# Attention in a transformer layer: where the small jobs stand among the score rounds, and the order of stores and loads in the prologue

### Which function is being tuned?

```python
x = L0_attn_x                                   # (8, 512, 256), float32
h = _layernorm(x)
qkv = h @ w_qkv
q, k, v = heads(jnp.split(qkv, 3, axis=-1))     # 16 heads of 16
q = q * cos + rotate_half(q) * sin              # "rotation"
k = k * cos + rotate_half(k) * sin
dots = jnp.einsum('bhid,bhjd->bhij', q, k) * hd ** (-0.5)
attn = softmax(dots, axis=-1)
out = jnp.einsum('bhij,bhjd->bhid', attn, v)
x = x + _layernorm(out @ w_out + b_out)
x = x + _layernorm(ffn(_layernorm(x)))
```

### What does the change do?

- `A_JOBS`: the two `turn` jobs of the first pair of groups (J = 0) join the first jobs, which take the banks `misc` and `av` in turn.
- `FIRST` and `STEADY`: nearly all jobs move to other rounds; an entry now also says how many groups ahead it works. Besides `m` in round 3 and `n` in round 5, rounds 1 and 7 of every group get a job. The first `xt`, `qk` jobs of sequence 1 stand ahead of the first natural tile or near it.
- `vector_engine`: `normalise`, which reads the bank after an `n` job, stands ahead of `row_max` in its round.
- `gpsimd_engine`: a rotation is split into its products (`rotated`) and its sum (`rope_add`), and the split of the maxima stands between these two.
- `sync_engine`: in the prologue sequence 1 of the input is loaded alone; both kinds (q and k) of J are stored before either is placed; sequences 2 to 7 are loaded behind the places of J = 0. In the loop stores and places follow the new rounds.

```diff
-        for b in range(1, B):
-            sp.dma_start(X[:, b * QT:(b + 1) * QT, :], x_v[...]).then_inc(x_rest, 16)
+        sp.dma_start(X[:, QT:2 * QT, :], x_v[:, QT:2 * QT, :]).then_inc(x_second, 16)
...
         for J in range(2):
             for kind in range(2):
                 store(J, kind)
+            for kind in range(2):
                 place(J, kind)
+            if J == 0:
+                for b in range(2, B):
+                    sp.dma_start(X[:, b * QT:(b + 1) * QT, :], x_v[...]).then_inc(x_rest, 16)
...
-    A_JOBS = [("xt", 0), ("xt", 1), ("qk", 0), ("qk", 1), ("qk", 2), ("v", 0), ("qk", 3), ("v", 1)]
-    FIRST = {(-5, 1): ("turn", 0, 0), (-5, 4): ("turn", 0, 1), (-5, 6): ("turn", 1, 0), (-4, 0): ("turn", 1, 1),
-             (-2, 2): ("xt", 1, 0), (-2, 4): ("xt", 1, 1), (-2, 6): ("qk", 1, 0), (-1, 0): ("qk", 1, 1),
-             (-1, 4): ("qk", 1, 2), (-1, 6): ("qk", 1, 3), ...}
-    STEADY = {(0, 0): ("turn", 1), (0, 1): ("v", 0), (0, 2): ("v", 1), (0, 4): ("xt", 0), (0, 6): ("xt", 1),
-              (1, 1): ("qk", 0), (1, 6): ("qk", 1), (2, 0): ("qk", 2), (2, 4): ("qk", 3),
-              (3, 1): ("turn", 0), (3, 4): ("turn", 0), (3, 6): ("turn", 1)}
+    A_JOBS = [("xt", 0), ("xt", 1), ("qk", 0), ("qk", 1), ("qk", 2), ("v", 0), ("qk", 3), ("v", 1), ("turn", 0), ("turn", 1)]
+    FIRST = {(-2, 5): ("turn", 1, 0), (-1, 0): ("turn", 1, 1)}
+    STEADY = {(0, 0): ("v", 4, 0), (0, 1): ("turn", 4, 1), (0, 2): ("v", 4, 1), (0, 4): ("xt", 8, 0), (0, 7): ("xt", 8, 1),
+              (1, 1): ("turn", 3, 2), (1, 7): ("turn", 3, 3), (2, 1): ("qk", 6, 0), (2, 4): ("qk", 6, 1), (2, 7): ("qk", 6, 2),
+              (3, 1): ("qk", 5, 3), (3, 7): ("turn", 5, 0)}
...
+            if before and before[0] == "n":
+                normalise(before[1])
             if natural_at(G, r):
                 row_max(*natural_at(G, r))
-            if before and before[0] == "n":
-                normalise(before[1])
...
+        for G in range(-2, NGT):
+            b = (G + 6) // NG
+            if G % NG == 3 and b < B:
+                rotated(b, 2)
+            if 0 <= G + 1 < NGT:
                 max_split(G + 1)
+            if G % NG == 2 and b < B:
+                for t in range(2):
+                    rotated(b, t)
+                    rope_add(b, t)
+            if G % NG == 3 and b < B:
+                rope_add(b, 2)
+                rotated(b, 3)
+                rope_add(b, 3)
```

More of the change, by code:

```diff
@@ L81, in attention @@
     held = sem("held")
-    zero_done, filled, x_first, x_rest, w_loaded, tables = (
-        sem(x) for x in "zero_done filled x_first x_rest w_loaded tables".split())
+    zero_done, filled, x_first, x_second, x_rest, w_loaded, tables = (
+        sem(x) for x in "zero_done filled x_first x_second x_rest w_loaded tables".split())
     w_hi_done, w_split, consts, rows_set, ones_v, stats_done, aggr_done = (
@@ L116, in av_at @@
         return (Ga, kt) if 0 <= Ga < NGT else None
-    A_JOBS = [("xt", 0), ("xt", 1), ("qk", 0), ("qk", 1), ("qk", 2), ("v", 0), ("qk", 3), ("v", 1)]
-    FIRST = {(-5, 1): ("turn", 0, 0), (-5, 4): ("turn", 0, 1), (-5, 6): ("turn", 1, 0), (-4, 0): ("turn", 1, 1),
[4 rows of a table removed]
-             (3, 2): ("turn", 4, 0)}
-    STEADY = {(0, 0): ("turn", 1), (0, 1): ("v", 0), (0, 2): ("v", 1), (0, 4): ("xt", 0), (0, 6): ("xt", 1),
-              (1, 1): ("qk", 0), (1, 6): ("qk", 1), (2, 0): ("qk", 2), (2, 4): ("qk", 3),
-              (3, 1): ("turn", 0), (3, 4): ("turn", 0), (3, 6): ("turn", 1)}
+    A_JOBS = [("xt", 0), ("xt", 1), ("qk", 0), ("qk", 1), ("qk", 2), ("v", 0), ("qk", 3), ("v", 1), ("turn", 0), ("turn", 1)]
[3 more added lines that the diff above has]
+              (3, 1): ("qk", 5, 3), (3, 7): ("turn", 5, 0)}
     def misc_at(G, r):
@@ L138, in misc_at @@
             return None
[L139 to L144, removed]
+        what, ahead, n = STEADY[G % NG, r]
+        b = (G + ahead) // NG
+        if not 1 <= b < B:
+            return None
+        return (what, 2 * b + n // 2, n % 2) if what == "turn" else (what, b, n)
     MISC = [(G, r, misc_at(G, r)) for G, r in ROUNDS if misc_at(G, r)] + [(NGT, 1, ("n", NGT - 1, 0))]
@@ L171, in norm_at @@
         b = (G + 9) // NG
-        return 2 if G == 0 else b if G % NG == 3 and 3 <= b < B else None
+        return b if G % NG == 3 and 2 <= b < B else None
     def sync_engine(sp):
@@ L179, in sync_engine @@
         sp.dma_start(sin[:, :, :], sin_in.rearrange("(t p) d -> p t d", p=P)).then_inc(tables, 16)
-        for b in range(1, B):
-            sp.dma_start(X[:, b * QT:(b + 1) * QT, :], x_v[:, b * QT:(b + 1) * QT, :]).then_inc(x_rest, 16)
+        sp.dma_start(X[:, QT:2 * QT, :], x_v[:, QT:2 * QT, :]).then_inc(x_second, 16)
         fill = rows_in.rearrange("(n s p) d -> n p s d", n=FILLS, p=P)
@@ L216, in sync_engine @@
                 store(J, kind)
+            for kind in range(2):
                 place(J, kind)
+            if J == 0:
+                for b in range(2, B):
+                    sp.dma_start(X[:, b * QT:(b + 1) * QT, :], x_v[:, b * QT:(b + 1) * QT, :]).then_inc(x_rest, 16)
         for G in range(-1, NGT):
[L219 to L236, removed]
+            turn, b = G % NG, (G + NG) // NG
+            if turn == 0 and 1 <= b < B:
+                store(2 * b, 0)
+                store(2 * b, 1)
+            if turn == 1 and 1 <= b < B:
+                store(2 * b + 1, 0)
+            if turn == 2 and 1 <= b < B:
+                store(2 * b + 1, 1)
+                place(2 * b + 1, 0)
             if 0 <= G + 1 < NGT:
                 place_maxima(G + 1)
-            if loading:
-                place(J, 1)
+            if turn == 2 and 1 <= b < B:
+                place(2 * b + 1, 1)
+            if turn == 0 and 1 <= b < B:
+                place(2 * b, 0)
+                place(2 * b, 1)
             if 0 <= G < FILLS:
@@ L259, in row_scale, with rotated @@
             nc.gpsimd.tensor_tensor(rstd[:, :], vareps[:, :], halves[:, :], ALU.pow).then_inc(rstd_done, 1)
-        def rope(b, t, elsewhere=2):
+        def rotated(b, t):
             n = b * QT + t
@@ L270, in rope, with rope_add @@
             rope_products(nc.gpsimd, t, rope_a, rope_b, rope_part)
+        def rope_add(b, t, elsewhere=2):
+            n = b * QT + t
             pool.wait_ge(rope_part, (n - elsewhere) * 3 + 3)
@@ L287, in gpsimd_engine @@
         for t in (0, 2):
-            rope(0, t, t // 2)
+            rotated(0, t)
+            rope_add(0, t, t // 2)
         row_scale(1)
[L290 to L294, removed]
-                max_split(G + 1)
+        for G in range(-2, NGT):
[3 more added lines that the diff above has]
+            if 0 <= G + 1 < NGT:
+                max_split(G + 1)
+            if G % NG == 2 and b < B:
[6 more added lines that the diff above has]
+                rope_add(b, 3)
             if norm_at(G) is not None:
                 row_scale(norm_at(G))
[L298 to L305, removed]
     def scalar_engine(act):
@@ L324, in a_job, with turned_high @@
                                bank[:, :].rearrange("p (h d) -> p h d", d=HD)).then_inc(v_done, 1)
+        def turned_high(J, kind, bank=misc):
+            act.wait_ge(turn_ps, J * 2 + kind + 1)
+            if J > 0:
+                act.wait_ge(stored[kind], 32 * J)
+            nc.scalar.copy(turned_hi[kind][:, :], bank[:, :]).then_inc(high_done, 1)
         def misc_job(what, Gm, p):
             if what == "turn":
[L328 to L331, removed]
+                turned_high(Gm, p)
             elif what == "m":
@@ L351, in scalar_engine @@
         for job, (what, n) in enumerate(A_JOBS):
-            a_job(0, what, n, (misc, av)[job % 2])
+            if what == "turn":
+                turned_high(0, n, (misc, av)[job % 2])
+            else:
+                a_job(0, what, n, (misc, av)[job % 2])
         for G, r in ROUNDS:
@@ L395, in xt_low, with turned_low @@
                                     ALU.subtract).then_inc(xtl_done, 1)
-        def turned_low(J, kind):
+        def turned_low(J, kind, bank=misc):
             dve.wait_ge(high_done, J * 2 + kind + 1)
-            nc.vector.tensor_tensor(turned_lo[kind][:, :], misc[:, :], turned_hi[kind][:, :].bitcast(F32),
+            nc.vector.tensor_tensor(turned_lo[kind][:, :], bank[:, :], turned_hi[kind][:, :].bitcast(F32),
                                     ALU.subtract).then_inc(low_done, 1)
@@ L433, in vector_engine @@
             xt_low(0, c, (misc, av)[c])
-        dve.wait_ge(x_rest, 16 * (B - 1))
+        dve.wait_ge(x_second, 16)
         for t in range(QT):
@@ L447, in vector_engine @@
             dve.sem_inc(qk_done, 1)
+        for kind in range(2):
+            turned_low(0, kind, (misc, av)[kind])
+        for t in range(QT):
+            norm_apply(1, t)
         for G, r in ROUNDS + TAIL:
@@ L456, in vector_engine @@
                 turned_low(*before[1:])
+            if before and before[0] == "n":
```

(27 more changed lines are left out.)

### What does the profiler show before the change?

The page is one execution under the profiler, slowest core; times in us unless marked ns, Lnnn a source line. Parts: engine busy times, 40 slices in busy tenths (PEclk is TensorE's granted clock), DMA queues, the critical chain, the costliest instruction groups (busy, mean ns, idle before and its releaser), DMA issues. The chain is left out here.

```text
span 1123.2 us, 16887 instructions
## 1 busy us (share of the span) xinstructions
PE 862.6 (77%) x4978; PEld 541.6 (48%) x4979; DVE 684.8 (61%) x1338; ACT 595.7 (53%) x1271; POOL 358.2 (32%) x431
## 2 busy tenths in 40 slices
PE   4277889889898888989885667529955999968781
PEld 3143433434344334443333566417844887857671
DVE  4367676866758686668832788763311666626775
ACT  2126656666666666667773666423311677744442
POOL 4150604214051231400000544306672111134883
PEclk9579999999999999999996887658986999979896
DMA  9636453544626344344001121002222455421443
GB/s 231 134 61 152 95 141 77 132 102 98 152 57 161 84 111 101 58 117 71 5 2 46 52 62 51 17 3 80 85 103 80 141 178 166 161 89 57 126 122 112
DMA packets 69666, 108.79 MB, mean 97 GB/s; under 512 B 9826, under 2 KB 39010, under 8 KB 69602
## 3 DMA queue, kind: packets, MB, share of 16 engines
q1 hardware_dynamic: 60578, 80.72, 30.6%
q0 software_dynamic: 9024, 27.27, 7.4%
HBM read 55.53 MB, written 50.33 MB: 94 GB/s over the span
## 5 line engine op out<-in xcount | busy, mean ns | idle before, releaser
L406 DVE TENSOR_REDUCE negmax<-ring 128x2 f32<-128x1024 f32 x256 | 310.9, 1221 | 124.2 <-PE ring L547 120.4
L361 ACT ACTIVATE probs<-score 128x512 f32<-128x512 f32 x512 | 278.5, 596 | 78.1 <-PE score L559 77.9
L559 PE MATMUL score<-q_st,k_st 64*128 64x512 f32 x512 | 211.4, 472 | 29.8 <-ACT probs L361 26.0
L547 PE MATMUL ring<-k_st,q_st 48*128 48x512 f32 x512 | 182.2, 460 | 13.5 <-DMA k_st<-turned 12.5
L559 PEld LDWEIGHTS score<-q_st,k_st 64*128 64x128 f32 x512 | 84.4, 187 | 156.4 <-ACT probs L361 80.7
L569 PE MATMUL av<-probs,v_aug 128*32 128x512 f32 x1024 | 141.6, 625 | 2.6 <-ACT probs L361 1.2
L280 POOL CAST part_r<-negmax 128x16 fp32r<-128x16 f32 x32 | 6.3, 196 | 279.6 <-DVE negmax L406 279.6
L1224 POOL DMA_INDIRECT rows_in<-O,slots_i x64 | 64.5, 1008 | 58.9 <-DVE slots_i L1210 32.0
L547 PEld LDWEIGHTS ring<-k_st,q_st 48*128 48x128 f32 x512 | 70.3, 190 | 18.6 <-issue 15.8
L1410 POOL DMA_INDIRECT e_picked<-rows_out,slots_i x64 | 68.0, 1062 | 24.0 <-issue 16.4
L155 POOL TENSOR_TENSOR scratch<-qk_raw,cos 128x512 f32<-128x512 f32 x30 | 38.3, 1277 | 105.7 <-ACT qk_raw L318 103.5
(11 more groups left out here) (210 smaller groups left out, 1949.5 us busy)
## 6 DMA issues: line engine op xcount, KB each, us to landing
q_st<-turned SPq DMA_DIRECT2D x96, 128.0 KB, 4.4
k_st<-turned SPq DMA_DIRECT2D x96, 128.0 KB, 4.3
rows_in<-zero SPq DMA_DIRECT2D x20, 512.0 KB, 3.9
m_rows<-rows_in SPq DMA_DIRECT2D x40, 256.0 KB, 2.7
rows_out<-m_y POOLq DMA_DIRECT2D x20, 512.0 KB, 3.4
X<-in_x SPq DMA_DIRECT2D x8, 512.0 KB, 7.1
turned<-turned_hiq SPq DMA_DIRECT2D x16, 256.0 KB, 3.2
turned<-turned_loq SPq DMA_DIRECT2D x16, 256.0 KB, 4.3
```

What stands on the lines that cost most here:

```text
L361: nc.scalar.activation(probs[r // 2 % 2][r % 2][:, a, :], score[:, a, :], ACT.Exp, scale=HD ** -0.5).then_inc(exp_done, 1)
L406: nc.vector.tensor_reduce(negmax[Gn % 2][:, t, 2 * p:2 * p + 2], ring[t % 2][:, :, :], AX.X, ALU.max, negate=True).then_inc(max_done, 1)
L547: last = nc.tensor.matmul(half[:, a, :], q[rows, t * P:(t + 1) * P], k[rows, :], start=True, stop=True)
L559: nc.tensor.matmul(score[:, a, :], k[rows, kt * P:(kt + 1) * P], q[rows, :], start=True, stop=True).then_inc(sc_ps, 1)
```

### How long did it take before?

| | before |
|---|---|
| median of the timed runs | 1120.47 us |
| profiled execution, its own time | 1124.88 us |
| span of the profiled execution | 1123.2 us |
| granted TensorE clock, mean of the span | 0.892 |
| TensorE matmul busy | 862.6 us (77%) |
| VectorE busy | 684.8 us (61%) |
| ScalarE busy | 595.7 us (53%) |
| GpSimd busy | 358.2 us (32%) |

### What was expected?

The prediction took TensorE, busy about 88% of the time from 80 to 560 us, as the bound. From 1120.5 us it subtracted 7 (prologue) and 12 (rounds), giving 1101.5, rounded to 1102 us, range 1090 to 1114.

### Faster or slower?

Faster: a run takes 4.6% less time than it did.

The changed kernel takes 1071.33 us (median of 9 runs, 1066.68 to 1080.24) against 1122.62 us for the kernel before in the same sessions (median of 10 runs). The ratio is 0.9541, with a 95% interval of 0.951 to 0.9571: about 51 us faster, where 19 us were forecast.

A forecast was written before the change was run, and what follows sets the result against it.

The forecast's parts named there:

- only idle time could go: Whole kernel: no matmul is added or removed, so the gain can come only out of TensorE's idle time.
- 12 us for these rounds: Rounds with small jobs: net gain of 12 us from removed normalisation waits and filled odd rounds, less some returning score waits.
- Waits for VectorE's read of the output: Jobs after round 5's `n` job: waits for VectorE's normalisation behind a row maximum, 14.8 us, nearly all should go.
- Scores waiting for the exponentials: Rounds: some removed waits return here; jobs in light odd rounds should win back some of the 22.2 us of score waits.
- The prologue: Start to first score: first natural tile 5.9 us earlier, 1 us more on the way to the score; 7 us gained.
- the 7.8 us I carried over: Prologue: time from issue of k's places to the first natural tile, assumed unchanged, giving the tile at about 46 us.
- The way to a slower kernel: Maxima's split and last-round `turn` hold TensorE 2 to 3 us in 7 sequences, rounds gain nothing: about 1127 us; slower 0.07.

### Why was the prediction wrong?

It called the kernel faster, and that was right. It said 1102 us (1090 to 1114) and the time was 1071.33 us: a gain of 51 us instead of 19. Its claim that only idle time could go failed as well: of the 54.3 us gained in the rounds with small jobs, 42.3 us were idle time, about 9.4 us were the same matmuls in less time, and 2.6 us were four jobs that had left this stretch.

The main cause of the gain is that TensorE hardly waits any more in the rounds with small jobs. Its idle time between the second and the twenty-sixth group fell from 51.7 to 9.4 us, and the clock that had sagged under these waits is granted in full (0.98 to 1.00, mean of the stretch). The sum had 12 us for these rounds, and they took 54.3 us less.

- **Waits for VectorE's read of the output, forecast 14.8 us: right in mechanism and size, but undervalued.** They went to zero. With that one exchange of two lines made alone in the kernel before, the time fell by 21.6 us (1102.75 against 1124.39 us), since 8.6 us of TensorE's busy time went with them, for the same 2174 matmuls.
- **Scores waiting for the exponentials: the wrong sign of the feedback.** I feared that part of the first gain would come back here and credited, net of all, 12 us for the rounds. These waits fell from 17.3 to 0.7 us in the rounds. They did not come from ScalarE being short of time (it was busy for 264 of the 413 us), but from odd rounds with no small job, where TensorE had 0.74 us of work, from the round's first score on, and then waited 0.5 to 0.6 us for the bank. A small job there runs in the time of the wait: a round of 1.34 us took 1.33 us with 0.66 us of transposes in it. With twelve projections moved from rounds 1 to rounds 2, twelve such waits (6.0 us) came back and the time was 1086.45 us. With 19 jobs of rounds 7 moved back to rounds 6, 11.0 us of these waits came back and the time was 1085.54 us.
- **Waits for the low parts of `xt` and `turn`: left out of the sum.** They fell from 15.5 to 7.3 us, as fewer of these jobs have a job in the very next round. A 3.0 us wait for one group's maxima went too.
- **The clock: left out of the sum, about 9 us.** I took the granted clock of the rounds for a constant. Six times in them the kernel before fell to 0.50, once after a wait of 3.0 us and five times after three waits of 0.73, about 0.94 and 0.60 us close together (which stand there eleven times, six of them without a fall), and the changed kernel never did. With the old order of reading and 19 jobs in rounds 6 it fell twice again: clock 0.99, 3.4 us more busy time than with the new order.
- **The prologue, forecast 7 us: wrong.** The issue of k's places (the DMAs that bring its operands) moved as said (38.58 us, forecast 38.4), but they took 10.5 us to the first natural tile instead of the 7.8 us I carried over, since q's and k's transfers now overlap: k's places for the first pair of groups take 7.2 us (median) from issue to landing, and those for the next pair, with no load of the input behind them, 6.9 us; in the kernel before, issued 8 us behind q's, the latter took 4.1 us. With the order undone it was 50.70 - 43.53 = 7.2 us to the tile again. The tile came at 49.06 instead of 46 us. What was left was lost further on, since SyncE issued the first maxima behind the places of the next pair: the first score moved by 0.6 us only. With the maxima issued first the first score came 4.7 us earlier, at 72.70 us, but the time, 1070.62 us, stayed as it was: 2.8 us of new waits and 2.4 us of longer busy time, at a clock of 0.68 instead of 0.80, stood between it and the maxima of the second group. With the prologue's order undone the ratio to before is the same, 0.9541.
- **The way to a slower kernel** (the maxima's split behind rotation products, and a `turn` in the last round of a group) did not show: no wait for the split stands in the rounds of the changed kernel, and the `turn` in round 7 costs the next job 0.7 us in five of them, 3.6 us in all.

So 14.8 us of reads, 16.6 us of score waits, 8.2 us of low parts, 3.0 us for the maxima, about 9.4 us from the clock and 2.6 us of jobs that moved out of the stretch make 54.6 us, against 54.3 us measured for the rounds. Of the clock's part 8.6 us came with the exchange of the two lines alone. The part not proven by a run of its own is the 8.2 + 3.0 us, which are read from the two traces.

### What carries over to other kernels?

In a loop where one engine hands a single bank on and sets the time, list all of its waits in the stretch, not only those that the change is aimed at, and ask for each whether its rounds still look the same: here the aimed-at waits were a third of what went. Work put where the engine waits anyway is free as far as the wait reaches, so spread small jobs over the rounds that have none, and let the reader empty the shared bank ahead of longer work of its own. And an earlier start is worth only what survives to the next common mark: look at what else stands in the issuing queue between the two.

### What did the runs show of the hardware that was not expected?

- Waits that are each under 1 us can cost TensorE its clock. After waits of 0.73, 0.94 and 0.60 us close together, and no longer one, the granted clock fell from 1.00 to 0.50 for about 3 us, in five of eleven such places. Taking away 14.8 us of waits, the 0.94 us among them, gave 8.6 us of busy time back as well, and these five falls did not come.
- A job of four 128 x 128 transposes (0.66 us) in an otherwise bare round changed the distance to the next round's first score from 1.34 to 1.33 us.
- Moving 12 projections of six matmuls each out of odd rounds cost 13.9 us in the rounds, more than the 8.6 us of waits that name a releaser; 4.3 us of it is longer busy time at a granted clock that rounds to 1.00.
